# A graph network on one core: the third weighted key one-hot of each batch moves from DVE to POOL

## The diff under test

In `batch_hot` DVE makes two of the three weighted key one-hots. The third is made by POOL with the same operation on the same operands, into `hotK[3]`, when the key one-hot is ready (`key_made`); TensorE waits for POOL's semaphore as well before a batch. `field` and `grid` are moved so that both engines can use them. POOL's part comes behind its two subtractions, and the copy on ACT that the second of them needs, which stood behind the third `pair_out` of the first half, now stands ahead of the first.

```diff
+            pool.wait_ge(tab_out, WQ)
+            for b in range(NBAT):
+                pool.wait_ge(key_made, b + 1)
+                nc.gpsimd.tensor_tensor(grid(hotK[b % RING][:, 3]), grid(hotK[b % RING][:, 0]),
+                                        field(4, b, KP // 2), ALU.mult).then_inc(hot3_ready, 1)
...
+            act.wait_ge(rest_ready, 1)
+            nc.scalar.copy(hp[1][:, :, :], h0).then_inc(h2_ready, 1)
             for h in range(NHALF):
                 for n in range(HPAIR):
                     pair_out(h, n)
-                    if h == 0 and n == 2:
-                        act.wait_ge(rest_ready, 1)
-                        nc.scalar.copy(hp[1][:, :, :], h0).then_inc(h2_ready, 1)
...
                 dve.wait_ge(key_made, b + 1)
-                for q in range(3):
+                for q in range(2):
                     last = nc.vector.tensor_tensor(grid(hotK[r][:, 1 + q]), grid(hotK[r][:, 0]),
                                                    field(2 + q, b, KP // 2), ALU.mult)
                 last.then_inc(hot_ready, 1)
...
                 if w % EB == 0:
                     pe.wait_ge(hot_ready, w // EB + 1)
+                    pe.wait_ge(hot3_ready, w // EB + 1)
```

More of the change, by code:

```diff
@@ L279, in build @@
         hot_ready = sem("hot_ready")
+        hot3_ready = sem("hot3_ready")
         win_done = sem("win_done")
@@ L344, in read, with field, grid @@
             return [eng.snap(g, min_val=0, max_val=most) for g in regs]
+        def field(f, b, pairs):
+            return tab[:, f, b * EB:(b + 1) * EB, :].rearrange("p w (o t) -> p w o t", o=1) \
+                .broadcast_to([P, EB, pairs, 2])
+        def grid(ap):
+            return ap.rearrange("p w (c t) -> p w c t", t=2)
         block = ctx.enter_context(nc.Block())
@@ L815, in _ @@
             keyGrid = iotaKey[:, :].rearrange("p (o c t) -> p o c t", o=1, t=2).broadcast_to([P, EB, KP // 2, 2])
[L817 to L822, removed]
             def batch_hot(b):
```

## The computation

```python
def gnn(h, e, src, dst, cond, U_W, U_b, Wih, Whh, bih, bhh):
    for k in range(3):
        x = concatenate([h[dst], h[src], e, cond_e], axis=-1)
        msg = x @ U_W[k].T + U_b[k]
        agg = segment_sum(msg, dst, num_segments=3125)
        h = gru_cell(agg, h, Wih[k], Whh[k], bih[k], bhh[k])
    return h

def weighted(h, src, dst, dt, norm, decay_lam):
    lam = relu(decay_lam[0]) + 0.0001
    w = norm * exp(-lam * dt)
    return segment_sum(h[src] * w[:, None], dst, num_segments=3125)

h = maximum(layernorm(x), 0)
x = x + gnn(h, edge_attr_64, src, dst, ...)
h = maximum(layernorm(x), 0)
x = x + weighted(h, src, dst, edge_weight, edge_weight_n2, decay_lam)
```

## The kernel as it stood

| | |
|---|---|
| median of three runs | 1104.5 us |
| the profiled execution's time, its span | 1106.12 us, 1103.9 us |
| PE busy | 916.3 us (83%) |
| DVE busy | 518.6 us (47%) |
| ACT busy | 306.0 us (28%) |
| POOL busy | 42.5 us (4%), 46 instructions |
| L836, the weighted key one-hots on DVE | 315 instructions, 154.7 us, mean 545 ns |
| chain that ended last | PE 61%, DVE 27%, issue 4%, ACT 4% |

### Profiler output for the unedited kernel

One profiled execution on the slowest core, in us unless ns is written; L12 is line 12 of the kernel. 1 busy time (PEld: TensorE's weight loads), 2 busy tenths in 40 slices (PEclk: granted clock), 3 DMA queues, 4 the chain that ended last, 5 costly groups with the idle time before them and its releaser, 6 DMA issues.

```text
span 1103.9 us, 17732 instructions
## 1 busy us (share of the span) xinstructions
PE 916.3 (83%) x7339; PEld 591.3 (54%) x7340; DVE 518.6 (47%) x1161; ACT 306.0 (28%) x589; POOL 42.5 (4%) x46
## 2 busy tenths in 40 slices
PE   0360898988876898898898799999699999599997
PEld 0250767777773777777344355554345554344454
DVE  4779969789673987968035401122401112500001
ACT  1561525253440535344223211112211111400000
POOL 2542000000000000000000000000000000000000
PEclk9995999899987989998899899999899999699999
DMA  5440276665826557582960053432052405446862
GB/s 162 144 126 19 66 288 155 226 206 175 266 68 262 145 205 231 161 270 66 382 260 1 1 209 112 195 132 105 1 209 105 163 1 232 186 171 260 340 274 59
DMA packets 134329, 183.22 MB, mean 166 GB/s; under 512 B 108526, under 2 KB 119247, under 8 KB 122594
## 3 DMA queue, kind: packets, MB, share of 16 engines
q1 hardware_dynamic: 129672, 175.67, 45.2%
q0 software_dynamic: 1008, 3.54, 1.0%
q10 hardware_dynamic: 3562, 2.80, 0.9%
HBM read 117.16 MB, written 64.83 MB: 165 GB/s over the span
## 4 chain that ended last, share of the span: by engine, by line
PE 61%; DVE 27%; issue 4%; ACT 4%; ACTq 2%; DVEq 1%; SPq 1%; DMA 0%
PE psum L1227 19%; PE psum L1310 12%; PE psum L1205 9%; DVE area L836 8%; DVE area L833 4%; DVE area L831 3%; PE psum L1250 3%; PE psum L1251 3%; PE psum L1146 2%; DVE area L844 2%; DVE sumE L857 2%; PE psum L1133 2%; PE psum L1240 2%; PE psum L1241 2%; PE psum L1254 1%
## 5 line engine op out<-in xcount | busy, mean ns | idle before, releaser
L1133 PE MATMUL psum<-area 128*128 128x150 bf16 x1050 | 166.3, 240 | 77.1 <-DVE area L836 64.0
L1227 PE MATMUL psum<-area,hp 128*128 128x450 f16 x1050 | 208.6, 360 | 5.3 <-DVE hp L1043 5.3
L1227 PEld LDWEIGHTS psum<-area,hp 128*128 128x128 bf16 x1050 | 103.7, 99 | 110.6 <-issue 12.3
L1135 PE MATMUL psum<-area 128*128 128x75 bf16 x1050 | 161.1, 203 | 0.1
L1134 PE MATMUL psum<-area 128*128 128x75 bf16 x1050 | 161.0, 203 | 0.0
L1133 PEld LDWEIGHTS psum<-area 128*128 128x128 bf16 x1050 | 107.0, 102 | 89.9 <-DVE area L836 32.9
L836 DVE TENSOR_TENSOR area<-area 128x760 bf16<-128x760 bf16 x315 | 154.7, 545 | 0.0
L624 ACT ACTIVATE area<-psum 128x450 f16<-128x450 f32 x175 | 96.7, 552 | 160.6 <-PE psum L1135 160.3
L1310 PE MATMUL psum<-area,firstAgg 128*128 128x450 f32 x350 | 135.8, 549 | 6.2 <-ACT firstAgg L583 6.2
L1007 DVE SCALAR_TENSOR_TENSOR area<-psum,bgate,area 128x450 f32<-128x450 f32 x21 | 14.4, 685 | 207.2 <-ACT area L657 207.2
L1146 PE MATMUL psum<-area,x_all 128*65 128x32 f32 x1568 | 107.9, 230 | 0.0
(11 more groups left out here) (192 smaller groups left out, 768.8 us busy)
## 6 DMA issues: line engine op xcount, KB each, us to landing
w_dram<-area SPq DMA_DIRECT2D x35, 1125.0 KB, 16.1
area<-c_dram SPq DMA_DIRECT2D x14, 2812.5 KB, 9.5
area<-w_dram SPq DMA_DIRECT2D x7, 5625.0 KB, 16.2
x_all<-in_edge_attr SPq DMA_DIRECT2D x196, 128.0 KB, 2.9
c_dram<-area SPq DMA_DIRECT2D x7, 2812.5 KB, 9.3
rec_dram<-area SPq DMA_DIRECT2D x1, 2240.0 KB, 9.1
out<-x_all SPq DMA_DIRECT2D x6, 256.0 KB
area<-in_dst SPq DMA_DIRECT2D x2, 384.0 KB
```

The lines of the kernel that those rows point to most:

```text
L1133: nc.tensor.matmul(ps, lo, K[:, 0:2, :], start=True, stop=False)
L1135: last = nc.tensor.matmul(ps[:, 1, :], lo, K[:, 3, :], start=False, stop=True)
L1227: last = nc.tensor.matmul(psP[J % 2][:, 0:HALF], hp[q][:, s, :], strmC[n % 3][:, s, :], start=s == 0 and q == 0, stop=s == HI - 1 and q == 2)
```

## A guess before measuring

DVE was taken to set the pace in the edge phase's seven halves. 7 x 12 x 0.8 = 67 us, plus 4.5 us in the first half, made about 72 us slower: 1177 us, between 1130 and 1230.

## On the chip

New time over old: 1.069, so slower.

The kernel after takes 1181.5 us (median of 4 runs, 1179.16 to 1183.0) against 1104.7 us, a ratio of 1.069 with a 95% interval of 1.067 to 1.071: 77 us slower. The profiled execution has a span of 1179.1 us.

The account below looks back on a forecast made before the run.

Parts of the forecast that it names:

- That POOL's instruction stops DVE: Edge phase: one engine waits out the other's whole instruction, so POOL's 1.5 us product lands on DVE's chain.
- The relief of DVE: Edge-phase batches: one of three one-hot products leaves DVE, taking 0.49 us a batch off it.
- The rival that bf16 products run beside POOL: Edge phase: DVE's bf16 products are not stopped, 84 batches lose 0.49 us each, about 1066 us; chance 0.1 for faster.
- What POOL's product costs DVE: Edge-phase batches: POOL's 760-column product, at about 2 ns a column, adds 1.5 us to DVE's chain.
- all serial: Two edge-phase batches with nothing of POOL's products beside DVE's work: 8.85 us instead of 6.83.
- the adds beside POOL: Two edge-phase batches where DVE's four adds reading PSUM (1.12 us) fit beside POOL: 7.75 us instead of 6.83.
- the forecast 1.6: Two edge-phase batches were taken to last 1.6 us longer, 0.8 us a batch.
- The 4.5 us of the first half: First half: three POOL products come after a POOL instruction and hold up DVE's table building by 4.5 us.
- 67: Edge phase: seven halves, 12 batches each on DVE's chain, 0.8 us a batch, 67 us slower.

## Review

### Why the prediction was right in direction and sum, and wrong in three terms

**The main cause.** POOL's product and DVE's operations with two SBUF inputs do not run at the same time. With the third one-hot made by nobody the kernel took 1065.1 us; with POOL doing the same product between buffers that nobody else uses, and nobody waiting for it, 1160.7 us. That is 95.6 us from POOL's instruction alone, and DVE's one-hot operations grew by 96.5 us. The 39.1 us that DVE's relief is worth is paid back more than twice. That leaves 56.5 us, and 20.8 us more come when TensorE has to wait for POOL's result: 77 us in all.

**That POOL's instruction stops DVE: right.** The prediction read this from two rows of the kernel before, a cast of 196 elements that lasted 6.31 us until POOL's subtraction of 7.28 us ended, and a start of that subtraction behind a row of DVE products. DVE's own two products beside POOL's went from 545 to 902 ns in the changed kernel. The Trainium skill, SBUF — State Buffer, SBUF: two separate sides, says that DVE and GpSimd share a port pair under an exclusive lock, held for a whole instruction, and that this concerns DVE operations in a 2-port mode, and those with two SBUF inputs when the GpSimd operation reads SBUF. The traces agree for products with two SBUF inputs (1.26 us of stop); the adds with one input in PSUM are not stopped (182 ns an add with and without POOL's operation).

**The relief of DVE: right.** The prediction took 0.49 us off DVE in 84 of 105 batches, 41 us; leaving the third product out of DVE's list, with nobody making it, gave 39.1 us.

**The rival that bf16 products run beside POOL, 1066 us: refuted** by the 95.6 us of POOL's product that nobody waits for. Its time was right for a kernel in which POOL does not make the product, 1065.1 us.

**What POOL's product costs DVE: the term was too high.** The prediction put 1.5 us on DVE's chain for each product, from the 2 ns a column of POOL's f32 subtractions, and took 1.6 us more for two batches, between all serial (+2.0 us) and the adds beside POOL (+0.9 us; 8.85 less 1.12 is 7.73 and not 7.75 us, which changes nothing). The stop measures 1.26 us, 1.66 ns a column. A pair in which POOL gets both turns takes 8.46 us for 6.83 before, 1.63 us more. That this is the forecast 1.6 is luck in part: the turn is shorter, and in this pair nothing of it falls beside the adds. And not all batches are such: 60 of POOL's 105 turns fall between two of DVE's products, 75 us in all, and most of the others pass while DVE stands or adds from PSUM. With nobody waiting for POOL, the kernel is 56.5 us slower than before (1160.7 against 1104.2), 0.67 us in each of 84 batches and not 0.8.

**The term that was missing: TensorE's wait for POOL.** The prediction added up DVE's work only. In the changed kernel POOL's product can be held off for 4 us while DVE goes through two batches; TensorE waits for it (93.1 us in all for POOL), and as the one-hots lie in a ring of three buffers, DVE then stops (83.4 us for TensorE, 54.6 with nobody waiting for POOL). The changed kernel takes 20.8 us more than the one in which nobody waits, 1181.5 against 1160.7 us, and its seventh half ends 19.8 us later (613.02 against 593.18). Beside that wait the two differ in which of the one-hot buffers POOL writes and TensorE reads and, in the first half only, in the place of a copy on ACT; but the changed kernel's first half ends the earlier of the two (171.09 against 173.46), so it is not the copy. TensorE's granted clock from 170 to 530 us is 0.83 in the one and 0.86 in the other, and what part of the 20.8 us is the slower clock behind the longer waits stays open. That the time can be had back is not shown: with DVE waiting for POOL's product in every batch from the fourth on the kernel took 1208.4 us.

**The 4.5 us of the first half: too high.** The table building on DVE was to end later, behind three products of POOL. Its last operation ends at 106.03 us (105.88 + 0.15) and ended at 106.11. DVE came to it 2.2 us earlier (75.42 against 77.63), 1.4 us of it for three products fewer and 0.8 us because it had begun its first batch earlier (68.43 against 69.25). POOL's products stopped it for 2.3 us (a cast of 1.84 us where it took 0.70, a scan of 2.43 for 2.32, an operation of 1050 elements of 2.32 for 1.24), half of the 4.5. That the first half ends 7.8 us later comes from its batches behind the tables.

So 67 + 4.5 us were forecast and 56 + 21 us measured: 1177 against 1181.5 us. The closeness is luck in part: two terms were 15 us too high together, and a missing one of 21 us made up for them.

### What to carry to other kernels

In this kernel, work moved from DVE to POOL was free only where DVE's other operations read PSUM or DVE stood still; beside bf16 operations with two SBUF inputs it cost DVE POOL's whole turn, 1.26 us for the 0.49 us taken off. Before such a move, look in the old trace for a short DVE instruction that lasts as long as a POOL instruction beside it, and add up the chain of whoever waits for the second engine as well as that of the first. To price such a move apart from its waits, let the second engine do the operation between buffers that nobody reads: it costs one run and separates contention from lateness.

### What the runs showed of the hardware that was not expected

- The turn is not always given after the DVE instruction in front. In the changed kernel POOL's product, issued 0.62 to 0.64 us after the key one-hot began, got in behind the next DVE instruction in some batches (273.02, ended 274.99) and in others stood behind eight DVE instructions, until DVE paused (250.90, two products ended at 257.94). What decides between the two was not tried, and stays open.
- POOL's turn is proportional to its columns: 0.63 us for 380 and 1.26 us for 760, about 1.66 ns a column, with no fixed part seen by DVE. From its issue the instruction takes 1.97 us; the first 0.65 us of it pass beside DVE's operation.
- TensorE's granted clock is lower where it stands longer in front of its batches: from 170 to 530 us it is 0.95 with the third one-hot made by nobody (55.0 us of standing in the whole kernel), 0.86 with POOL's product that nobody waits for (107.6 us) and 0.83 in the changed kernel (124.1 us). From the first to the second TensorE's part of the chain did not grow (681 and 673 us).
